# A graph network's second stage: VectorE makes both halves of the kept z blocks, and the order of checks and mixes is laid out anew

### What is the reference?

```python
def _L0(x, A_in, A):                     # first layer, N = 2048, D = 512
    adj = (A + A.T) * 0.5 + I
    dinv = sum(adj, axis=1) ** -0.5
    adj = dinv[:, None] * adj * dinv[None, :]
    return A_in @ adj @ x              # A_in is the adjacency too: y = A @ (adj_norm @ x)

def _L1(x, adj, W_seq, a1, a2, W_out, b_out):      # 16 heads of 32
    seq = (x @ W_seq).reshape(N, H, DH)
    scores = leaky_relu(seq@a1 [:, None] + seq@a2 [None, :], 0.2) + (1 - adj) * -65500
    hidden = (softmax(scores) @ seq).reshape(N, D)
    return elu(hidden @ W_out + b_out)

x = layernorm(x + _L0(x, adj, adj))
x = layernorm(x + _L1(x, adj, W_seq, a1, a2, W_out, b_out))
```

### What was edited?

For the 8 kept blocks `rest_z` on VectorE now waits for the block itself and makes `z_hi` (a tensor_scalar out of PSUM) before `z_lo`; ScalarE makes `z_hi` of the 8 late blocks only. The 40 checks are cut differently: 34 instead of 33 stand ahead of the third stage, three of them ahead of `mark_needed`, 16 instead of 13 ahead of the first `mark_extra`, 19 instead of 16 ahead of `place_pairs`. `select_nodes`, `less_diag` and the splits of `w_seq` and `wa` change place, and on TensorE the own rows' mix of blocks 6 and 4 moves later.

```diff
--- before.py
+++ after.py
@@ -447,8 +447,8 @@
 
         z_order = [*range(KEPT, NB), *range(KEPT - 1, -1, -1)]
         z_bank = [*range(LATE)] + [n % 2 for n in range(KEPT)]
-        gaps = [3, 2, 4, 4, 2, 1, 4, 5, 4, 4, 3, 1, NC - 37]
-        first_of = [sum(gaps[:g]) for g in range(len(gaps) + 1)]
+
+        ahead = 34
 
         def half_cols(half):
             return slice(half * HALF, (half + 1) * HALF)
@@ -677,10 +677,7 @@
 
             def lead_z(n):
                 j = z_order[n]
-                if n < LATE:
-                    act.wait_ge(late_done, n + 1)
-                else:
-                    act.wait_ge(block_done, n - LATE + 1)
+                act.wait_ge(late_done, n + 1)
                 if n == 0:
                     act.wait_ge(wz_ready, 1)
 
@@ -695,8 +692,8 @@
                 act.wait_ge(squared, c + 1)
                 nc.scalar.activation(t, t, ACT.Square, bias=exps[:, 2:3], accum_out=faults[:, NC + c:NC + c + 1]).then_inc(checked, 1)
 
-            def checks(g):
-                for c in range(first_of[g], first_of[g + 1]):
+            def checks(first, last):
+                for c in range(first, last):
                     check(c)
 
             act.wait_ge(rs_turned, 1)
@@ -720,35 +717,31 @@
                     lead_v(k - 1)
             lead_v(NB - 1)
             act.wait_ge(consts, 6)
-            for n in range(LATE + 1):
+            for n in range(LATE):
                 lead_z(n)
-            checks(0)
-            lead_z(LATE + 1)
-            checks(1)
-            checks(2)
-            lead_z(LATE + 2)
-            checks(3)
-            lead_z(LATE + 3)
-            checks(4)
-            checks(5)
-            lead_z(LATE + 4)
-            checks(6)
+            checks(0, 2)
+            checks(2, 6)
+            checks(6, 10)
+            checks(10, 15)
+            checks(15, 18)
+            checks(18, 20)
+            act.wait_ge(mixed, 1)
+            nc.scalar.dma_start(w_raw[:], w_v).then_inc(wx_in, 16)
+            checks(20, 22)
             act.wait_ge(pair_got, 1)
             nc.scalar.copy(pair_rows[:], pick_rows.rearrange("p (b i) -> p b i", i=P)).then_inc(pairs_kept, 1)
-            lead_z(LATE + 5)
-            act.wait_ge(mixed, 1)
-            nc.scalar.dma_start(w_raw[:], w_v).then_inc(wx_in, 16)
-            checks(7)
+            checks(22, 24)
             act.wait_ge(mixed, 2)
             for b in range(OB):
                 nc.scalar.dma_start(x_t[b][:], x_b[b]).then_inc(xo_in, 16)
-            checks(8)
-            lead_z(LATE + 6)
+            checks(24, 29)
+            nc.scalar.copy(wa_both[:, :, 0, :], wa[:]).then_inc(wsplit_hi, 1)
+            checks(29, 30)
             act.wait_ge(wx_in, 16)
             nc.scalar.copy(w_part[0][:], w_raw[:]).then_inc(wsplit_hi, 1)
-            nc.scalar.copy(wa_both[:, :, 0, :], wa[:]).then_inc(wsplit_hi, 1)
-            checks(9)
-            lead_z(LATE + 7)
+            checks(30, ahead - 1)
+            act.wait_ge(block_done, KEPT)
+            checks(ahead - 1, ahead)
             nc.scalar.dma_start(wo_raw[:], wo_v).then_inc(near.wo_in.sem, 16)
             nc.scalar.dma_start(bob[:], row_of(b_out)).then_inc(near.b_in.sem, 16)
 
@@ -801,14 +794,14 @@
             act.wait_ge(near_scored, 2)
             nc.scalar.copy(turned_near[:], ps_near).then_inc(scores_kept, 1)
             lead_out_weights(near)
-            checks(10)
+            checks(ahead, ahead + 2)
             act.wait_ge(*near.shifted(1))
             nc.scalar.activation(scores[1][:], scores[0][:], ACT.Exp).then_inc(near.exp_ready.sem, 1)
             keep_x1(near, x1, x1_less, EB)
-            checks(11)
+            checks(ahead + 2, ahead + 3)
             for b in range(OB):
                 lead_hidden(near, b)
-            checks(12)
+            checks(ahead + 3, NC)
             for b in range(OB):
                 elu_exp(near, b)
             norm_first(near)
@@ -892,6 +885,10 @@
 
             def rest_z(n):
                 j = z_order[n]
+                if n >= LATE:
+
+                    dve.wait_ge(block_done, n - LATE + 1)
+                    nc.vector.tensor_scalar(z_hi[j][:], acc[:, z_bank[n], :], w_z[:, j:j + 1], None, ALU.mult).then_inc(zhi_ready, 1)
                 dve.wait_ge(zhi_ready, n + 1)
                 nc.vector.scalar_tensor_tensor(out=z_lo[j][:], in0=acc[:, z_bank[n], :], scalar=w_z[:, j:j + 1],
                                                in1=z_hi[j][:].bitcast(F32), op0=ALU.mult, op1=ALU.subtract).then_inc(zlo_ready, 1)
@@ -1086,43 +1083,43 @@
 
             for n in range(LATE):
                 rest_z(n)
+            checks(0, 3)
             mark_needed()
             rest_z(LATE)
-            checks(0)
+            checks(3, 6)
             find_places()
             place_extra()
+            rest_z(LATE + 1)
+            checks(6, 8)
+            take_list()
             weigh_choice()
-            rest_z(LATE + 1)
-            checks(1)
-            take_list()
-            checks(2)
+            checks(8, 11)
             rest_z(LATE + 2)
-            checks(3)
+            checks(11, 16)
             rest_z(LATE + 3)
             for g in range(3):
                 mark_extra(g)
-            checks(4)
+            checks(16, 18)
             for g in range(3, 6):
                 mark_extra(g)
-            checks(5)
+            checks(18, 19)
             rest_z(LATE + 4)
             for g in range(6, 8):
                 mark_extra(g)
             place_pairs()
-            checks(6)
+            checks(19, 22)
             take_pairs()
             rest_z(LATE + 5)
-            checks(7)
-            select_nodes()
-            checks(8)
+            checks(22, 30)
             less_diag(1)
             rest_z(LATE + 6)
-            checks(9)
-            dve.wait_ge(wsplit_hi, 2)
-            nc.vector.tensor_tensor(w_part[1][:], w_raw[:], w_part[0][:].bitcast(F32), ALU.subtract).then_inc(wsplit_lo, 1)
-            nc.vector.tensor_tensor(wa_both[:, :, 1, :], wa[:], wa_both[:, :, 0, :].bitcast(F32), ALU.subtract).then_inc(wsplit_lo, 1)
+            select_nodes()
+            checks(30, ahead)
             less_diag(0)
             rest_z(LATE + 7)
+            dve.wait_ge(wsplit_hi, 2)
+            nc.vector.tensor_tensor(wa_both[:, :, 1, :], wa[:], wa_both[:, :, 0, :].bitcast(F32), ALU.subtract).then_inc(wsplit_lo, 1)
+            nc.vector.tensor_tensor(w_part[1][:], w_raw[:], w_part[0][:].bitcast(F32), ALU.subtract).then_inc(wsplit_lo, 1)
 
             def rest_out_weights(path):
                 dve.wait_ge(*path.wosplit_hi(1))
@@ -1265,8 +1262,8 @@
                                     got[OB].rearrange("p (b h d) -> p b h d", b=1, d=DH),
                                     over_features(pair_weight[:].rearrange("p (b h) -> p b h", b=1), 1), ALU.mult).then_inc(near.weighted.sem, 1)
             rest_out_weights(near)
-            checks(11)
-            tail(near, x1_less, lambda: checks(12), lambda: (mark_exact(), choose_way()))
+            checks(ahead + 2, ahead + 3)
+            tail(near, x1_less, lambda: checks(ahead + 3, NC), lambda: (mark_exact(), choose_way()))
             dve.wait_ge(flag_ready, 1)
             general = dve.value_load(flag[0:1, 0:1], min_val=0, max_val=1)
             with dve.If(general == 0):
@@ -1506,7 +1503,6 @@
             kept_part(LATE + 2, range(NB))
             mix([12, 13, 14, 15, 7], own)
             kept_part(LATE + 3, range(NB))
-            mix([6], own)
             pe.wait_ge(list_ready, 1)
             for g in range(3):
                 turn_extra(g, 0)
@@ -1527,9 +1523,9 @@
             kept_part(LATE + 6, second)
             mix([6, 5, 4, 3], extra)
             kept_part(LATE + 7, range(NB))
-            mix([5, 4], own)
+            mix([6, 5], own)
             mix([2, 1, 0], extra)
-            mix([3, 2, 1, 0], own)
+            mix([4, 3, 2, 1, 0], own)
 
             def turn_x1(path, i, src, bank):
                 pe.wait_ge(*path.x1_ready(i + 1))
```

### What did one profiled run look like?

How to read it: one execution, slowest core, us unless ns; L and a number is a source line. 1 busy time by engine, 2 the same in 40 slices (tenths; PEclk the granted TensorE clock), 3 DMA queues, 4 the chain that set the end, 5 groups by cost and what they waited for, 6 DMA issues and landing times.

```text
span 265.7 us, 3007 instructions; the slowest of 8 cores (255.3 to 265.7 us)
## 1 busy us (share of the span) xinstructions
PE 208.3 (78%) x1001; PEld 169.1 (64%) x1001; DVE 165.5 (62%) x381; ACT 131.9 (50%) x239; POOL 25.3 (10%) x50
## 2 busy tenths in 40 slices
PE   0299798899988999999954999999520959997820
PEld 0197686688766788888834878888310749776610
DVE  1231889956779729942278497424759785768580
ACT  1536957776773716361374408332779014741720
POOL 8000310221111000030000000300000210000000
PEclk9997799999999999999996899999955797999785
DMA  3999999999995404779976715888885900140001
GB/s 105 282 310 334 316 250 300 302 332 331 339 266 171 108 16 64 191 117 296 255 149 191 153 53 114 127 256 242 223 246 113 285 19 0 39 109 12 0 36 56
DMA packets 19239, 47.22 MB, mean 178 GB/s; under 512 B 2176, under 2 KB 5264, under 8 KB 16784
## 3 DMA queue, kind: packets, MB, share of 16 engines
q1 hardware_dynamic: 17280, 41.44, 57.9%
q10 hardware_dynamic: 1488, 2.88, 3.2%
q0 software_dynamic: 448, 2.62, 2.8%
HBM read 46.41 MB, written 0.53 MB: 177 GB/s over the span
## 4 chain that ended last, share of the span: by engine, by line
DVE 32%; DMA 25%; PE 23%; ACT 10%; issue 6%; SPq 1%; POOL 1%; POOLq 0%; DVEq 0%; ACTq 0%
DMA t_part<-adj_t 17%; PE acc L1369 8%; PE acc L1383 4%; DMA a_ring<-adj 4%; DVE t_part L996 4%; DMA w_early<-w_seq 4%; ACT a_part L696 3%; DVE a_part L1000 3%; ACT a_part L694 3%; DVE v_lo L890 2%; DVE late L869 2%; DVE top_val L900 2%; PE acc L1590 2%; DVE kept L871 2%; PE acc L1563 1%
## 5 line engine op out<-in xcount | busy, mean ns | idle before, releaser
L1369 PE MATMUL acc<-v_hi,late 128*128 128x512 f32 x128 | 52.7, 412 | 4.9 <-DVE v_lo L890 3.7
L694 ACT ACTIVATE a_part<-a_part,exps 128x512 f32<-128x512 f32 (+3 forms) x40 | 26.1, 652 | 58.4 <-DVE a_part L1000 58.3
L1369 PE MATMUL acc<-v_lo,late 128*128 128x512 f32 x128 | 51.6, 403 | 0.0
L1383 PE MATMUL acc<-v_hi,kept 128*128 128x512 f32 x128 | 51.2, 400 | 0.0
L1383 PE MATMUL acc<-v_lo,kept 128*128 128x512 f32 x128 | 50.4, 394 | 0.0
L996 DVE SCALAR_TENSOR_TENSOR t_part<-a_part,t_part 128x512 f32<-128x512 f32 (+3 forms) x40 | 24.2, 605 | 26.9 <-DMA t_part<-adj_t 26.8
L654 ACT ACTIVATE junk<-a_ring 128x2048 bf16<-128x2048 f32 x14 | 26.7, 1909 | 14.1 <-DMA a_ring<-adj 14.1
L1369 PEld LDWEIGHTS acc<-v_hi,late 128*128 128x128 f32 x128 | 25.2, 197 | 13.3 <-issue 6.7
L1369 PEld LDWEIGHTS acc<-v_lo,late 128*128 128x128 f32 x128 | 25.2, 197 | 5.1
L1383 PEld LDWEIGHTS acc<-v_hi,kept 128*128 128x128 f32 x128 | 24.5, 191 | 5.0
L1383 PEld LDWEIGHTS acc<-v_lo,kept 128*128 128x128 f32 x128 | 24.4, 191 | 4.9
(11 more groups left out here) (251 smaller groups left out, 314.8 us busy)
## 6 DMA issues: line engine op xcount, KB each, us to landing
a_ring<-adj SPq DMA_DIRECT2D x14, 1024.0 KB, 9.4
a_part<-adj SPq DMA_DIRECT2D x28, 256.0 KB, 6.5
t_part<-adj_t SPq DMA_DIRECT2D x28, 256.0 KB, 5.8
x_tile<-x SPq DMA_DIRECT2D x16, 256.0 KB, 9.1
own_rows<-adj SPq DMA_DIRECT2D x2, 1024.0 KB, 9.9
w_early<-w_seq SPq DMA_DIRECT2D x1, 1024.0 KB, 10.1
rs_row<-rs_flat SPq DMA_DIRECT2D x1, 1024.0 KB, 13.6
w_raw<-w_seq ACTq DMA_DIRECT2D x1, 1024.0 KB, 17.9
```

The source lines that it names most:

```text
L694: nc.scalar.activation(t, t, ACT.Square, scale=2.0, bias=exps[:, 2:3]).then_inc(squared, 1)
L1369: mm = nc.tensor.matmul(acc[:, j, :], late_cols(k)[:, j, :], v[:, k, :], start=(k == 0 and n == 0), stop=(k == NB - 1 and n == 1))
L1383: mm = nc.tensor.matmul(acc[:, bank, :], kept[:, j, k, :], v[:, k, :], start=(k == 0 and i == 0), stop=(k == NB - 1 and i == 1))
```

### How long did it take before?

| | |
|---|---|
| median of 3 runs | 267.24 us (267.17 to 268.13) |
| profiled execution: its time, its span on the slowest core | 267.5 us, 265.7 us |
| spans of the 8 cores | 255.3 to 265.7 us |
| PE, DVE, ACT busy | 208.3 (78%), 165.5 (62%), 131.9 us (50%) |
| one check on DVE (L996, L1000), mean | 605 + 667 ns |
| one check on ACT (L694, L696), mean | 652 + 659 ns |
| `z_hi` on ACT (L688), `z_lo` on DVE (L896), mean | 691, 745 ns |
| DMA moved | 47.22 MB, mean 178 GB/s |
| chain that ended last | DVE 32%, DMA 25%, PE 23%, ACT 10% |

### What was expected?

TensorE was taken to stand waiting for VectorE's late `z_lo` and `e_cols`; 7 + 4 - 1.3 - about 2 us gives roughly 8 us, hence 259.5 us, range 254.5 to 266.0.

### Faster or slower?

Change in run time: -3.7%.

| | before | after |
|---|---|---|
| median | 267.69 us (267.17 to 269.1, 4 runs) | 260.52 us (256.72 to 263.38, 4 runs) |
| profiled execution: time, span | 267.5, 265.7 us | 256.7, 254.9 us |
| spans of the cores | 255.3 to 265.7 us | 245.1 to 254.9 us |

The ratio is 0.9625 (95% interval 0.9525 to 0.9726). Sent again on another chip beside the experiments, the changed kernel had a ratio of 0.9753 (0.9662 to 0.9845). By these two ratios the change makes the kernel 2.5 and 3.8% faster; the two intervals together reach from 1.6 to 4.8%.

What follows compares the result with a forecast made beforehand.

Steps and rivals of the forecast that it cites:

- the weight split: Split of `w_seq` (2.3 us) moves behind the last `z_lo`; distance from there to first `x_t` grows from 2.1 to about 4 us.
- The hand-over of z from ScalarE to VectorE is worth a net of 7 us: VectorE makes `z_hi` itself: 12.3 us wait taken apart, about 0.67 us more per block, 5.4 over eight, net 7 us.
- Check transfers start 4 us earlier, and 4 us come through: Three checks move into VectorE's idle time before `mark_needed`; check loads start perhaps 4 us earlier, counted as 4 us.
- Sixteen checks ahead of the first marks make the list and the marks later, at about 2 us: Sixteen checks instead of thirteen ahead of the first `e_cols`; later list and marks cost about 2 us.
- the check more: One check more ahead of the last block, 34 for 33, costing 1.3 us of VectorE.
- The first stall of TensorE stays at 7 to 9 us, the second shrinks from 14.8 to about 6: TensorE's wait for `e_cols` (6.9 us) stays, at 7 to 9 us; its wait for last two `z_lo` shrinks to about 6.
- the feared way to the other side: Sixteen checks, slowed by row gathers, hold first `e_cols` back 8 us more; time ends near 270 us; slower 0.11.
- The tail gives nothing back: The tail is unchanged in length and gives back nothing of the roughly 8 us gained.

Runs made afterwards that it cites:

- the first part of the new order: Undone in the changed kernel: no check ahead of `mark_needed`, three instead of six ahead of `find_places`, five instead of eight ahead of `take_list`; 266.2 us, ratio 0.995 to before.
- its middle: Undone in the changed kernel: 9, 13, 15, 16, 20 checks done instead of 11, 16, 18, 19, 22 from second kept block's z to `take_pairs`; 265.61 us, ratio 0.9938 to before.

### Why was the prediction right in its total and wrong in steps that it was added up from?

**The total.** The prediction was 259.5 us, 8 us faster, within 254.5 to 266.0; measured were 260.52 us against 267.69 us, and 0.9753 of before on a second chip.

**The main cause.** The stage ends when VectorE has made the last low half of z, and VectorE does its work in program order, the 40 checks of the adjacency among it. SyncE may load the next piece for a check only when VectorE has compared an older one (three buffers), so whenever VectorE does something else for long, or waits, the buffers stand full and transfers stop. The change removes VectorE's waits for others and spends that time on checks ahead of its long stretches. On the slowest core its waits in the stage fell from 26.8 us (check data) + 12.3 (high half of z from ScalarE) + 4.9 (the count of needed rows) to 26.7 + 0.4 (TensorE) + 1.1, which is 15.8 us less; eight high halves at 0.78 us each and one check more cost 7 us, the weight split behind the last z instead of ahead of it takes off 2.4 us. That makes 11 us; 10.3 us were measured at the last low half of z, 9.3 us at the first operation of the third stage, which now stands behind the weight split, and 10.8 us at the end of the span. SyncE's wait at a full ring fell from 49.8 to 36.9 us, and from 98 to 168 us the core moved 188 GB/s instead of 153.

The runs show that most of it is one mechanism and not a sum of parts: the high half of z moved to VectorE alone gave a ratio of 0.999; the three early checks alone 0.9945; the new order with the high half left on ScalarE 265.2 against 269.4 us; and undoing alone the first part of the new order, or its middle, left 0.995 and 0.994 where the whole had 0.9625 and 0.9753. Two parts of the change were never taken back alone: the weight split behind the last low half of z (by the timeline 2.4 us less ahead of it and 1.0 us more behind it), and the two mixes that TensorE does later.

**"The hand-over of z from ScalarE to VectorE is worth a net of 7 us": the step that failed.** The arithmetic was right as VectorE's time (12.3 us of waits against about 6 us of work) and wrong as time on the path. With this part alone, in the old order, the kernel took 269.6 us against 269.4. The mean wait for check data rose from 23.7 to 27.5 us and the waits for TensorE from 6.3 to 8.5 us. A wait removed ahead of another wait only moves the engine to that one sooner. In the new order the same part was worth 4 to 7 us.

**"Check transfers start 4 us earlier, and 4 us come through": wrong as a term of its own.** The first reload was asked for 5.8 us sooner against the request ahead of it. But alone, the three early checks gave 0.55% (1.5 us), and the last low half of z came at the same time as before (201.7 against 201.6 us in the mean). With three buffers an early start is used up within three pieces, unless the next checks follow: the ring then stood full for 10.3 us instead of 4.5 while VectorE made the one-hot rows. In the changed kernel the start itself is the smaller part. With the early reloads held back by 4.5 us and the three checks kept, the last low half of z came 1.3 to 2.7 us later in the mean; with no check ahead of the count of needed rows, and three instead of six ahead of the one-hot rows, it came 5.5 to 6.9 us later. VectorE's wait for the count, 4.9 us before and 1.1 us after, is then idle again. So more of the gain goes with the checks done in that wait than with the start of the transfers; the two were not fully taken apart.

**"Sixteen checks ahead of the first marks make the list and the marks later, at about 2 us": wrong in sign.** In the mean over the cores the list came 1.3 us later, but the first marks 2.3 us earlier. With thirteen checks there, and sixteen instead of nineteen ahead of the pairs, the kernel was only 0.6% faster than before (ratio 0.9938), and the last low half of z came 3.0 to 4.4 us later in the mean.

**Why the total came out all the same.** On the slowest core of the finished kernel the terms have nearly the sizes that were forecast: 12.3 - 6.2 - 0.4 = 5.7 us for the hand-over (forecast 7), 3.8 us of idle time used (4), 0.9 us for the check more, a short one (1.3), and 1.4 us from the weight split: 10.0 us, where 9.3 were measured at the first operation of the third stage. They add up only because the wait for check data did not grow (26.8 and 26.7 us). The prediction gave no reason for that. It was the order of the checks, which stands in the sum as a cost alone, and in the old order the two large terms came to 0 and 1.5 us. That the sum met the time is in this respect luck.

**"The first stall of TensorE stays at 7 to 9 us, the second shrinks from 14.8 to about 6": half right.** The second fell to 7.3 us. The first fell as well, from 6.9 to 4.4 us. The sixteenth check was done at 137.8 us, where before only thirteen were done at 138.2: the transfers kept up with the three checks more. Behind it VectorE no longer waits 2.4 us for ScalarE's high half ahead of the marks, so the first marks start at 139.2 us instead of 141.3. That is also why the feared way to the other side, the marks held back by 8 us, did not come. It comes nearer when the six first checks are put in a row ahead of the list of extra rows: the list is 7 us later, the first marks 8 us, and the ratio 0.997.

**"The tail gives nothing back": right.** On the slowest core the third stage took 58.2 us from its first operation before and 56.7 us after, but the mean over the 8 cores is 58.4 us in both, with single cores from 56.4 to 60.8 us. The 1.5 us are such a spread and no part of the gain.

**A rule beside the rows.** The Trainium skill, "Perfetto Trace Analysis", section "Identifying the Most-Contended Engine", says to optimise first the engine with the highest occupancy, and to judge TensorE by its weight loads rather than its matmul busy time. By that measure the two engines stand nearly level here, 64% of the span for TensorE's weight loads and 62% for VectorE, and the gain came from VectorE's order. The page's section "Optimization Strategy" says to look for what ends the gaps on the engine chosen. The trace agrees that this leads to the place: TensorE's gaps ended with VectorE's low halves of z (14.8 us) and its marks (6.9 us). The same section says that the same gap repeating on the engine that should be saturated can mean too few buffers. VectorE's 12 waits for check data could be read so, but a deeper ring was not tried.

What stays open: how the gain divides between fuller transfers and TensorE's earlier inputs. With the middle of the order as before, the wait for data hardly rose in the mean (24.9 against 23.8 us), yet TensorE waited 11.1 us for low halves of z instead of 4.5; with the first part as before the wait for data rose to 26.3 us.

### What carries over to other kernels?

When one engine works through a fixed order that includes the consumption of a small ring of buffers, count for each long stretch without a consumer how many pieces were consumed ahead of it, and look at how long the issuing queue waits for a free buffer, stretch by stretch: in this kernel that wait showed where transfers were lost (49.8 and 36.9 us), while the wait for data stayed the same (26.8 and 26.7 us). Look also where such a stretch begins: here the wait moved from one stretch to the next when only one of them was mended (12.2 to 6.4 us, then 4.5 to 10.3). Price a removed wait at what the next wait on the same engine leaves of it; here 12.3 us removed alone were worth nothing, and worth 4 to 7 us once the order was changed too. Test the parts of such a change by undoing each in the finished kernel too, since the hand-over of z and the early checks, each added alone to the old one, showed almost none of their worth.

### What did the runs show of the hardware?

Of VectorE's elementwise operations on float32 out of PSUM, one with a single tensor operand took as long as one with two: the high half of z, a tensor_scalar of 128x512, took 745 ns and the low half, with a second tensor operand, 747 ns, while a tensor_scalar of 128x1024 out of SBUF, twice the elements, took 692 ns. From the page of the changed kernel (line, engine, operation, shape, count, busy us and mean ns, idle before):

```profile
L862 DVE TENSOR_SCALAR late<-a_ring 128x1024 fp32r<-128x1024 f32 x14 | 9.7, 692 | 5.4 <-PE acc L1366 5.1
...
L893 DVE SCALAR_TENSOR_TENSOR z_lo<-acc,w_z,z_hi 128x512 fp32r<-128x512 f32 x16 | 11.4, 747 | 1.9 <-ACT z_hi L685 1.6
```

The Trainium skill, "VectorE: DVE Perf Modes", section "Why PSUM operands drop a tier", says that a float32 operation with an operand in PSUM gets the base rate only; the trace agrees, as half the elements took longer with the operand in PSUM, 745 against 692 ns. I had put 0.67 us on each high half; back to back with the low half each took 0.78 us.

The cores of one execution differ by more than the parts of this change: the first operation of the third stage came at 185.6 us on one core of the changed kernel and at 198.25 us on the slowest, although all run the same program. Of these 12.7 us, 6.8 are waits for check data (19.9 and 26.7 us), and 5.3 were there at the start of the stage, where the count of needed rows was ready at 94.4 and at 99.7 us. A long wait for data alone does not make a core the slowest: another waited 27.2 us and reached the third stage at 195.8 us.
